# Writing out the tile loops of three stages on every engine

### What does this kernel compute?

```python
(pf, _), _ = jax.lax.scan(step, (params0, mom0), (Kc, Vc))     # 8 steps
mem_tok = _mem_read(Q, pf)
tokens = jnp.concatenate([P16, mem_tok, x], axis=1)
o = causal_attention(tokens @ Wqkv_attn.T)                     # 16 heads of 16
y = gelu((o @ Wo.T) @ ffW1.T + ffb1) @ ffW2.T + ffb2           # tokens of x only
x = _layernorm(x + y * _mem_read((y @ Wqkv.T)[..., :D], pf))
h = silu(x @ w1.T * s1) * (x @ w2.T * s2)
h = gelu(h @ h1.T * sh1); h = gelu(h @ h2.T * sh2)
x = _layernorm(x + h @ w3.T * s3)
```

### What does the change do?

The hardware loops over tiles of the three stages become Python loops on all engines that have them, so every iteration has instructions of its own and its index is a constant. The loops of the scan and the loop that stores the projection's tiles on the DMA queue stay. Eleven places change in the same way:

```diff
 # DMA queue
-            with sp.Fori(0, NT - 2) as i:
+            for i in range(0, NT - 2):
                 next_o(i + 2)
                 next_x(i + 1)
                 store_x1(i)
...
-                with sp.Fori(0, NT - 1) as i:
+                for i in range(0, NT - 1):
                     sp.wait_ge(x1_lo, i + 1)
                     load_x1(i + 1)
                     layers(i, 0, N_LAYER)
...
-            with pool.Fori(1, NT) as i:
+            for i in range(1, NT):
                 normalise_o(i)
...
-            with pe.Fori(0, NT) as i:
+            for i in range(0, NT):
                 pe.wait_ge(xp_lo, i + 1)
...
-            with pe.Fori(0, NT - 1) as i:
+            for i in range(0, NT - 1):
                 mix_tile(i)
...
-                with pe.Fori(1, NT - 1) as i:
+                for i in range(1, NT - 1):
                     tile(i)
...
-            with act.Fori(0, NT - 1) as i:
+            for i in range(0, NT - 1):
                 proj_tile(i)
...
-            with act.Fori(0, NT - 1) as i:
+            for i in range(0, NT - 1):
                 mix_tile(i)
...
-            with act.Fori(0, NT - 1) as i:
+            for i in range(0, NT - 1):
                 gated_tile(i)
...
-            with dve.Fori(0, NT - 1) as i:
+            for i in range(0, NT - 1):
                 proj_tile(i)
...
-            with dve.Fori(1, NT - 2) as i:
+            for i in range(1, NT - 2):
                 mix_tile(i)
...
-            with dve.Fori(0, NT - 1) as i:
+            for i in range(0, NT - 1):
                 gated_tile(i)
```

### What did one profiled run look like?

The page is one execution under the profiler, slowest core; times in us unless marked ns, Lnnn a source line. Parts: engine busy times, 40 slices in busy tenths (PEclk is TensorE's granted clock), DMA queues, the critical chain, the costliest instruction groups (busy, mean ns, idle before and its releaser), DMA issues. The chain is left out here.

```text
span 2700.5 us, 41447 instructions
## 1 busy us (share of the span) xinstructions
PE 2508.2 (93%) x14606; PEld 1572.5 (58%) x14606; DVE 1738.1 (64%) x3522; ACT 1556.7 (58%) x2211; POOL 206.7 (8%) x302
## 2 busy tenths in 40 slices
PE   7999999999999999999999999998989999999998
PEld 4557864333333333333333333988878888888886
DVE  3556567888888888888888884777752434234342
ACT  3335524666766676676667678675654444344442
POOL 4221000000000000000000013000000000000000
PEclk9999987999999999999999999999999999999999
DMA  4558871110111110111111011211122000000000
GB/s 162 202 208 282 292 269 55 62 37 31 63 62 63 59 62 28 41 63 63 63 59 63 16 53 45 69 54 61 40 103 85 24 24 21 3 23 23 23 16 8
DMA packets 105007, 201.10 MB, mean 74 GB/s; under 512 B 10338, under 2 KB 56674, under 8 KB 96482
## 3 DMA queue, kind: packets, MB, share of 16 engines
q1 hardware_dynamic: 104868, 199.31, 21.0%
HBM read 114.84 MB, written 83.90 MB: 74 GB/s over the span
## 5 line engine op out<-in xcount | busy, mean ns | idle before, releaser
L1427 ACT ACTIVATE probs<-ps 128x1024 f32<-128x1024 f32 (+3 forms) x960 | 847.7, 936 | 336.4 <-PE ps L1074 336.1
L1768 DVE TENSOR_REDUCE cmax<-ps 128x1 f32<-128x512 f32 (+4 forms) x1408 | 726.9, 569 | 140.3 <-PE ps L1037 136.1
L1037 PE MATMUL ps<-k_stack,q_stack 64*128 64x512 f32 (+4 forms) x1920 | 616.8, 450 | 91.2 <-DVE cmax L1765 63.6
L1037 PEld LDWEIGHTS ps<-k_stack,q_stack 64*128 64x128 f32 x1920 | 283.9, 188 | 615.4 <-DVE cmax L1768 399.6
L1091 PE MATMUL ps<-probs,v_aug 128*32 128x512 f32 (+3 forms) x3840 | 472.2, 564 | 0.1
L1765 DVE CUSTOM_DVE_ANT_0 masked<-ps,mask_qk 128x512 bf16<-128x512 f32 x512 | 332.6, 687 | 70.0 <-PE ps L1037 68.5
L1074 PE MATMUL ps<-q_stack,k_stack 64*128 64x512 f32 (+2 forms) x1920 | 327.5, 393 | 14.4 <-ACT neg_row L1417 8.1
L1239 PE MATMUL ps<-a_hi,ffw_rest 128*128 128x512 f32 x640 | 252.0, 394 | 0.3 <-PEq L1266 0.3
L1593 ACT ACTIVATE full<-ps,cols 128x512 f32<-128x512 f32 x128 | 88.3, 690 | 281.5 <-PE ps L1239 281.5
L1239 PE MATMUL ps<-a_lo,ffw_rest 128*128 128x512 f32 x640 | 249.1, 389 | 0.0
L1074 PEld LDWEIGHTS ps<-q_stack,k_stack 64*128 64x128 f32 x1920 | 188.2, 186 | 80.6 <-ACT probs L1427 40.6
(11 more groups left out here) (224 smaller groups left out, 3108.7 us busy)
## 6 DMA issues: line engine op xcount, KB each, us to landing
k_stack<-k_hi SPq DMA_DIRECT2D x32, 544.0 KB
v_aug<-v_aug SPq DMA_DIRECT2D x16, 1088.0 KB
ffw_in<-ffw SPq DMA_DIRECT2D x8, 1408.0 KB, 8.8
ffw_hi<-ffw_hi_st SPq DMA_DIRECT2D x8, 1408.0 KB, 4.8
ffw_lo<-ffw_lo_st SPq DMA_DIRECT2D x8, 1408.0 KB, 5.7
k_stack<-k_lo SPq DMA_DIRECT2D x16, 544.0 KB
v_aug<-vx_st SPq DMA_DIRECT2D x32, 256.0 KB, 3.4
v_aug<-vm_st SPq DMA_DIRECT2D x32, 256.0 KB, 3.8
```

The costliest lines, as they stand in the source:

```text
L1037: nc.tensor.matmul(chunk_ps[(ti, m)][:, 0:w], q_stack[par][rows, hl // 2, q0:q0 + P], k_stack[par][rows, hl // 2, first:first + w], start= ...
L1427: nc.scalar.activation(probs[:, n % NP_SLOTS, :, first:TILE], score_ps(b, pair)[:, :, first:TILE], ACT.Exp, scale=SCALE).then_inc(exp_done, 1)
L1768: nc.vector.tensor_reduce(dst, chunk, AX.X, ALU.max).then_inc(max_taken, 1)
```

### What were the times without the change?

| what | value |
|---|---|
| median of three runs | 2699.93 us (2698.06 to 2702.78) |
| the profiled execution's own time | 2702.51 us |
| its span | 2700.5 us, 41447 instructions |
| TensorE busy | 2508.2 us (93%), 14606 matmuls |
| VectorE busy | 1738.1 us (64%) |
| ScalarE busy | 1556.7 us (58%) |
| GpSimd busy | 206.7 us (8%) |
| mean granted TensorE clock | 0.982 of full speed |

### What happened to the run time?

The kernel needs nearly the same time, 0.15% less.

The changed kernel takes 2695.91 us (median of 20 runs, 2693.99 to 2700.6) against 2700.55 us before in as many runs: a ratio of 0.9985, with a 95% interval of 0.9978 to 0.9992. That is 4.6 us less, and by the interval 2 to 6 us. (The diff has twelve places; the "eleven" in front of it is a miscount.)

A forecast was written before the change was run, and what follows sets the result against it. TensorE was taken to set the pace where the change acts. Projection and gated network 0, mixing hand-overs 0 to -3.5 us, fetching 0, on 2699.9 us, gave 2699 us, range 2692 to 2707 us.

The forecast's parts named there:

- the sum behind it: Whole kernel: 0 to -3.5 us on 2699.9 us, with projection and gated network at 0 and nothing added for fetching.
- the projection at 0: Projection: TensorE is busy 50.00 of 50 us, a stretch containing loop back edges, so the change gains 0 there.
- Shorter hand-overs in the mixing stage: Seven looped mixing tiles: less register arithmetic for waits and branches saves at most 0.5 us each, 3.5 us at best.
- the 0.95 us wait for the squares: Wait in the mixing tile before the change; the ceiling of 0.5 us a tile was estimated as a share of it.
- the arithmetic runs ahead of the work or beside it: Looped mixing tiles: register arithmetic for waits and branches overlaps the engines' work, so likely gain is 1 us or nothing.
- A back edge costs nothing that shows: Loop ends: TensorE is fully busy in projection and gated network; in mixing the next tile's first matmul starts before the old ones end.
- The gated network: 0: Gated network: TensorE is busy 100.00 of 100 us, back edges included, so the change gains 0.
- Straight code has to be fetched; nothing added for it: Written-out code: fetching takes 0.2% of DMA time and keeps up in the straight-code attention, so 0 us is added.
- the way to the slower side: Projection: TensorE's fetches queue behind DMA transfers, losing 1 to 2 us in each of 8 tiles, about 2712 us; slower by over 0.2%: 0.19.

### Why was the prediction right or wrong?

The forecast was 2699 us, in a range of 2692 to 2707 us, and most likely no change by more than 0.2%; measured were 2695.91 us against 2700.55 us, a gain of 0.15% (0.08 to 0.22%). The time lies in the range, but partly by luck: the sum behind it allowed for 0 to 3.5 us of gain, all of it in the mixing stage, and the gain was 4.6 us, by the profiles 2.3 us of it in the projection, where the sum had nothing.

The main cause of the gain is not the loops. It is two costs that the loops brought with them: a table load on ScalarE in the middle of each projection tile, and register arithmetic that starts only behind a wait that blocks, in the mixing stage. Both go away with every loop in place: with the Silu's table loaded at the head of each projection tile and the pairs of waits in the mixing stage turned round, the kernel with all its hardware loops took 2696.53 us, 0.9985 of the kernel before, the same ratio as the change. Its profile has all of the projection's gain (165.50 us, against 165.47 us written out and 167.77 us before) and two thirds of the mixing stage's (295.33 us, against 294.34 and 297.41 us); the last third is open. With everything written out except ScalarE's projection loop and the mixing loops of TensorE, ScalarE and VectorE it took 2699.85 us, 0.9995 (0.9986 to 1.0005).

Point by point:

- **The forecast put the projection at 0, because TensorE is busy 50.00 of 50 us there. This step failed.** The projection got 2.30 us shorter between the profiled executions, 0.26 us in each looped tile. "Busy 100%" was taken for "never waits". The starts of the matmuls say otherwise: before, the two ahead of the memory network's second layer began at 284.17 us, and the next group 0.60 us later; after, the distance is 0.45 us. The modelled end of a matmul covers such a gap. The Trainium skill, Perfetto Trace Analysis, in its opening, also calls the busy time of matmuls a bad measure because they are pipelined; this trace agrees, with the same 50.00 us in both kernels. The cause was a table load of 1.28 us on ScalarE in front of the Silu, in each of the seven looped tiles; a second one stood at the tile's first copy. The change left one of these 14 loads. With ScalarE's projection loop alone put back into the changed kernel, a tile went from 19.40 to 19.60 us, 0.20 of the 0.26 us; with all loops kept but the load at the tile's head, it took 19.44 us.
- **Shorter hand-overs in the mixing stage: at most 0.5 us a tile, 3.5 us at best, more likely 1 us or nothing.** The place and the term (register arithmetic for the waits) were right, the likely size was not: a looped tile went from 40.90 to about 40.45 us and the stage from 297.41 to 294.34 us, 3.1 us. That the ceiling held is luck: it was taken as a share of the 0.95 us wait for the squares, and that wait is 0.95 us after the change as well. The step that failed is that the arithmetic runs ahead of the work or beside it, because the matmuls follow one another without gaps; yet TensorE idles for 4 us in such a tile. Where a step has two waits and the first one blocks, the arithmetic for the second starts after the release. TensorE started 0.13 us after the end of the update it waits for in each looped tile, and 0.05 us after it when written out, or with the loops kept and only the order of the waits turned. VectorE's wait between its two deviations fell from 0.40 to 0.21 us in the same two ways; 0.09 us of that is such an instruction, and what the other 0.10 us is stays open.
- **A back edge costs nothing that shows.** Held, as far as the looped tiles show: with all back edges in place, a projection tile took 19.44 and a mixing tile 40.37 us, against 19.40 and 40.45 us without them.
- **The gated network: 0.** Held: from its first matmul to the end both traces show 682.5 us (2700.5 - 2018.03 and 2692.3 - 2009.83).
- **Straight code has to be fetched; nothing added for it.** Held: 1.84 instead of 1.29 MB were fetched, the attention took 1337.62 instead of 1337.74 us, and the projection got faster with the DMA engines busy 0.83 of the time. So the way to the slower side, 1 to 2 us lost to late fetches in each projection tile, did not happen.

The forecast's time was 3 us high, and its change 3.7 us too small (0.9 instead of 4.6 us; the median of the kernel before rose from 2699.93 us in three runs to 2700.55 us in twenty). By the profiles 2.3 us of that are the projection's and about 2 us the mixing stage's beyond the 1 us that was thought likely.

### What carries over to other kernels?

In this kernel the loops' branches cost nothing that shows. Look instead for what stands in the program only because of the loop: a table load at the head of every iteration and another in front of the first function that needs a different table, and register arithmetic between waits. Here both could be taken off the path without writing the loop out: call the function that the iteration needs while the engine is idle, and put the wait that ends last at the end of a group of waits. The order has to be looked at tile by tile, as the mixing stage's end took 0.5 us longer with the turned one. And to see whether a busy TensorE waits, measure the distance between starts of matmuls against the usual pace (0.45 us here for two of 512 columns), not the busy share.

### What did the runs show of the hardware that was not expected?

- A table load between two activations costs its 1.28 us and hardly more: the copy ahead of it ended at 280.74 + 0.59 = 281.33 us, the Silu behind it started at 282.64 us, 1.31 us later. The Trainium skill, ScalarE: Activation LUTs, section "What ACT_TABLE_LOAD costs", adds a drain of about 1.38 us to each switch to a different set; the trace shows none here, and the measurement decides.
- A register instruction behind a wait that blocks costs 0.08 us on TensorE (0.13 instead of 0.05 us from the end of the update to the matmul, in seven looped tiles and the eighth outside the loop of the same kernel) and 0.09 us on VectorE (0.30 instead of 0.21 us between the deviations).
- Written-out code of three stages with 0.55 MB more to fetch showed no cost in the times of its stages, even with the DMA engines busy 0.83 of the time.
- In six kernels with the same scan its last update came anywhere between 205.40 and 208.43 us, one profile each, with a granted clock of 0.70 over 10 us in the slowest. A difference of 8 us between two single profiles can be 3 us chance.
